# An attention and expert kernel whose first expert tiles are drawn up in two stages instead of one

## The edit

The first stage keeps 8 tiles from two batches (`EARLIEST`). A second stage (`MORE`) takes 4 more from the counts of three batches, and may be loaded once batch 2 is scattered. The last stage has 13 tiles instead of 17, and 14 stay between. The table of the first stage moves ahead in attention's last unit, the new one stands where it stood. The last batch's back is laid out one diagonal per third of a tile (10 thirds instead of 8), and its route is packed: the choices in two thirds, all scatters and the counts in one. Loads are issued four tiles ahead throughout.

```diff
-FIRST, LAST = 8, 17
+EARLIEST, MORE, LAST = 8, 4, 13
+FIRST = EARLIEST + MORE
...
-LATE = 2
...
-    "first_tiles": (1.35, 1.4),
+    "first_tiles": (1.021, 1.022),
+    "more_tiles": (1.35, 1.4),
...
 def back_steps(tiles):
 
     kinds = ("z_rows", "z_cols", "out_rows", "norm2", None, "h2_cols", "router")
-    return [(kinds[n - j], t) for n in range(len(tiles) - 1 + len(kinds)) for j, t in enumerate(tiles)
-            if 0 <= n - j < len(kinds) and kinds[n - j]]
+    return [[(kinds[n - j], t) for j, t in enumerate(tiles) if 0 <= n - j < len(kinds) and kinds[n - j]]
+            for n in range(len(tiles) - 1 + len(kinds))]
...
                     spread(s, WHEN["first_tiles"], [("counts", 0), ("table", 0, 0), ("table", 0, 1)])
+                    spread(s, WHEN["more_tiles"], [("counts", 1), ("table", 1, 0), ("table", 1, 1), ("table", 1, 2)])
...
-    back = back_steps(range(b * TT, (b + 1) * TT))
-    route = [[("gate", b)], [("choose", b, 0)], [("choose", b, 1)], [("choose", b, 2)], [("choose", b, 3), ("rank", b)],
-             scatters(b)[:TT], [("counts", 1)], scatters(b)[TT:] + [("fill",)]]
-    route += [[("table", stage, part)] for stage in (1, 2) for part in range(5 - 2 * stage + stage // 2)]
-    beside = [back[n:n + 3] for n in range(0, len(back), 3)] + route
+    route = [[("gate", b)], [("choose", b, 0), ("choose", b, 1)], [("choose", b, 2), ("choose", b, 3)], [("rank", b)],
+             scatters(b) + [("counts", 2)], [("table", 2, 0), ("fill",)], [("table", 2, 1)], [("table", 2, 2)],
+             [("table", 3, 0)], [("table", 3, 1)]]
+    beside = back_steps(range(b * TT, (b + 1) * TT)) + route
...
 def loads_at(tile):
 
-    def at(k):
-        return max(0, k - AHEAD if k < FIRST else max(k - AHEAD, FIRST - LATE))
-
-    return [k for k in range(TILES) if at(k) == tile]
+    return [k for k in range(TILES) if max(0, k - AHEAD) == tile]
...
             def load_rows(k):
+                if k == EARLIEST:
+                    sp.wait_ge(table_ready, 2)
+                    for i in range(TT):
+                        sp.wait_ge(scattered[i], 16 * 2 * (B - 1))
                 if k == FIRST:
 
-                    sp.wait_ge(table_ready, 2)
+                    sp.wait_ge(table_ready, 3)
                     for i in range(TT):
                         sp.wait_ge(scattered[i], 16 * 2 * B)
                     sp.wait_ge(filled, 16 * E)
                     sp.wait_ge(null_stored, 16)
...
+                elif (stage, part) == (1, 0):
+                    prefix(ntile[:, :])
+                    share(took_more[:, :], ntile[:, :], MORE)
+                    own(dve.tensor_tensor(took_both[:, :], took[:, :], took_more[:, :], ALU.add))
+                elif (stage, part) == (1, 1):
+                    passed(MORE, took_more[:, :], took[:, :])
+                elif (stage, part) == (1, 2):
+                    entries(EARLIEST, MORE, took[:, :])
```

More of the change, by code:

```diff
@@ L49 @@
 TILES = 2 * N // P + E - 1
-FIRST, LAST = 8, 17
+EARLIEST, MORE, LAST = 8, 4, 13
+FIRST = EARLIEST + MORE
 MIDDLE = TILES - FIRST - LAST
 DIRECT = FIRST + MIDDLE
-assert FIRST * P <= 2 * (N - 2 * T) - E * (P - 1)
+assert EARLIEST * P <= 2 * (N - 2 * T) - E * (P - 1) and FIRST * P <= 2 * (N - T) - E * (P - 1)
 assert (FIRST + LAST - 1) * P < 2 * N - E * (P - 1)
@@ L155, in attention_steps @@
             if b < B - 2:
-                spread(s, "back", back_steps((first, first + 1)))
+                spread(s, "back", sum(back_steps((first, first + 1)), []))
             elif half == 0:
-                spread(s, WHEN["back_2"], back_steps(range(first, first + TT)))
+                spread(s, WHEN["back_2"], sum(back_steps(range(first, first + TT)), []))
         if s == 4:
@@ L375, in build @@
         took = sb("took", [1, E])
+        took_more = sb("took_more", [1, E])
+        took_both = sb("took_both", [1, E])
         took_last = sb("took_last", [1, E])
@@ L539, in load_rows @@
                 if k == DIRECT:
-                    sp.wait_ge(table_ready, 3)
+                    sp.wait_ge(table_ready, 4)
                 if k >= XG_RING:
@@ L924, in _ @@
                     k = key[1] + 2
[L925 to L928, removed]
+                    if k in (EARLIEST, FIRST, DIRECT):
+                        act.wait_ge(table_ready, 2 + (EARLIEST, FIRST, DIRECT).index(k))
                     e = act.value_load(table[0:1, 0, k:k + 1], min_val=0, max_val=E - 1)
@@ L1159, in _ @@
                 elif kind == "counts":
-                    b = (1, B - 1)[key[1]]
+                    b = key[1] + 1
                     pe.wait_ge(chosen_ready, b + 1)
@@ L1270, in count_tiles @@
                                           tile_no[:, 0:E].unsqueeze(1).to_broadcast(wide), ALU.is_ge))
-                else:
+                if stage == 2:
                     own(dve.tensor_tensor(fill_f[:, :], misc[0:1, 0:E], base_e[0:1, :], ALU.add))
                 dve.tensor_copy(count_f[:, :], misc[0:1, 0:E]).then_inc(dve_evac, 1)
-                if stage == 1:
+                if stage == 2:
                     dve.tensor_copy(fill_i[:, :], fill_f[:, :]).then_inc(fill_ready, 1)
@@ L1277, in count_tiles @@
                 whole_tiles(ntile[:, :])
-                if stage == 1:
-                    own(dve.tensor_tensor(ntile[:, :], ntile[:, :], took[:, :], ALU.subtract))
+                if stage >= 1:
+                    own(dve.tensor_tensor(ntile[:, :], ntile[:, :], (took, took_both)[stage - 1][:, :], ALU.subtract))
             def fill_table(stage, part):
                 if (stage, part) == (0, 0):
-                    passed(FIRST, ntile[:, :])
-                    share(took[:, :], ntile[:, :], FIRST)
+                    passed(EARLIEST, ntile[:, :])
+                    share(took[:, :], ntile[:, :], EARLIEST)
                 elif (stage, part) == (0, 1):
-                    entries(0, FIRST)
+                    entries(0, EARLIEST)
                 elif (stage, part) == (1, 0):
                     prefix(ntile[:, :])
+                    share(took_more[:, :], ntile[:, :], MORE)
[4 more added lines that the diff above has]
+                    entries(EARLIEST, MORE, took[:, :])
+                elif (stage, part) == (2, 0):
+                    prefix(ntile[:, :])
                     share(took_last[:, :], ntile[:, :], LAST)
-                    own(dve.tensor_tensor(skipped[:, :], took[:, :], took_last[:, :], ALU.add))
+                    own(dve.tensor_tensor(skipped[:, :], took_both[:, :], took_last[:, :], ALU.add))
                     own(dve.tensor_scalar(count_f[:, :], count_f[:, :], float(P - 1), None, ALU.add))
-                elif (stage, part) == (1, 1):
+                elif (stage, part) == (2, 1):
                     whole_tiles(nmiddle[:, :])
@@ L1297, in fill_table @@
                     passed(MIDDLE, nmiddle[:, :], skipped[:, :])
-                elif (stage, part) == (1, 2):
+                elif (stage, part) == (2, 2):
                     entries(FIRST, MIDDLE, skipped[:, :])
-                elif (stage, part) == (2, 0):
-                    passed(LAST, took_last[:, :], took[:, :])
+                elif (stage, part) == (3, 0):
+                    passed(LAST, took_last[:, :], took_both[:, :])
                 else:
-                    entries(DIRECT, LAST, took[:, :])
+                    entries(DIRECT, LAST, took_both[:, :])
             def rows_out(k):
```

## The program it belongs to

```python
h = _layernorm(x, axis=-1) * (1 + ca) + sa
x = x + ga * _L0_attn_ref(h, Wq, Wk, Wv, Wo)          # 16 heads of 16, causal
h = _layernorm(x, axis=-1) * (1 + cb) + sb
# the experts:
probs = softmax(h @ gate_w)
topk_vals, topk_idx = top_k(probs, 2)
combine = einsum('tke,tk->te', one_hot(topk_idx, 8), topk_vals)
gate = silu(einsum('td,edf->etf', h, w1)); up = einsum('td,edf->etf', h, w3)
y = einsum('te,etd->td', combine, einsum('etf,efd->etd', gate * up, w2))
x = x + gb * y
```

## Where the time went without the edit

| | before |
|---|---|
| time, median of 3 (us) | 526.94 |
| profiled execution: time / span (us) | 528.28 / 526.5 |
| PE busy over the span | 480.3 us, 91% |
| DVE / ACT / POOL busy | 53% / 48% / 42% |
| PE busy in 335 to 340 us | 0.68 of 5.00 us |
| granted clock in 340 to 345 us | 0.66 |
| PE busy in 350 to 510 us | all of it |

### Profiler output for the unedited kernel

One profiled execution on the slowest core, in us unless ns is written; L12 is line 12 of the kernel. 1 busy time (PEld: TensorE's weight loads), 2 busy tenths in 40 slices (PEclk: granted clock), 3 DMA queues, 4 the chain that ended last, 5 costly groups with the idle time before them and its releaser, 6 DMA issues.

```text
span 526.5 us, 9998 instructions
## 1 busy us (share of the span) xinstructions
PE 480.3 (91%) x3410; PEld 352.3 (67%) x3410; DVE 280.8 (53%) x795; ACT 255.1 (48%) x417; POOL 219.0 (42%) x240
## 2 busy tenths in 40 slices
PE   6988899999998989899778988699999999999994
PEld 4343534465544655355438878699999999999993
DVE  3676678668887677778344536623222222222221
ACT  3332556754684546755772463235444454444420
POOL 7150211213520664164363726553544542555432
PEclk8887999999999989899996999999999999999999
DMA  8690428633340624359592223654444446554422
GB/s 281 188 246 8 121 62 251 199 102 80 107 121 3 203 73 134 80 184 373 192 339 60 62 42 93 150 90 72 73 74 77 65 78 190 87 90 79 68 34 30
DMA packets 40548, 63.98 MB, mean 122 GB/s; under 512 B 4647, under 2 KB 31471, under 8 KB 38931
## 3 DMA queue, kind: packets, MB, share of 16 engines
q1 hardware_dynamic: 31475, 48.87, 31.1%
q0 software_dynamic: 9024, 14.47, 15.6%
HBM read 44.05 MB, written 21.38 MB: 124 GB/s over the span
## 4 chain that ended last, share of the span: by engine, by line
PE 67%; DVE 12%; DMA 9%; issue 4%; ACT 3%; SPq 3%; POOL 1%; DVEq 0%; ACTq 0%; POOLq 0%
PE mx L991 26%; PE st L1001 12%; PE misc L1045 5%; PE mx L1066 5%; PE pv L1115 4%; DVE mx L1405 3%; PE st L1098 3%; DMA arena<-w 2%; DMA arena<-split_dram 2%; PE misc L1137 2%; PE misc L1037 2%; PE st L983 2%; DMA split_dram<-arena 2%; DVE row_max L1409 2%; DMA arena<-wk 1%
## 5 line engine op out<-in xcount | busy, mean ns | idle before, releaser
L991 PE MATMUL mx<-arena 128*128 128x128 f32 x1248 | 156.2, 280 | 1.0 <-DVE arena L1310 1.0
L991 PEld LDWEIGHTS mx<-arena 128*128 128x128 f32 x1248 | 152.4, 196 | 3.2 <-DVE arena L1310 1.3
L894 ACT ACTIVATE arena<-st 128x512 f32<-128x512 f32 (+1 forms) x176 | 92.4, 555 | 52.0 <-PE st L1102 50.8
L931 ACT ACTIVATE arena<-arena 128x2048 f32 x37 | 70.7, 1912 | 65.1 <-PE mx L991 61.5
L1405 DVE CUSTOM_DVE_ANT_0 mx<-mx,max_mask 128x384 f32<-128x384 f32 (+1 forms) x128 | 78.3, 636 | 12.2 <-PE mx L1066 11.8
L1066 PE MATMUL mx<-arena 96*128 96x128 bf16 (+3 forms) x256 | 66.0, 314 | 12.1 <-DVE row_max L1405 5.4
L1001 PE MATMUL st<-arena 128*128 x312 | 74.0, 380 | 1.3 <-DVE arena L1332 0.9
L1098 PE MATMUL st<-arena 99*128 99x512 bf16 (+3 forms) x256 | 62.8, 305 | 0.5 <-ACT arena L894 0.3
L1001 PEld LDWEIGHTS st<-arena 128*128 128x128 f32 x312 | 56.3, 190 | 7.8 <-issue 1.7
L758 POOL DMA_INDIRECT sum_dram<-arena x22 | 35.0, 1589 | 52.2 <-DVE arena L1332 47.9
L1316 DVE TENSOR_TENSOR arena<-arena,mx 128x512 f32<-128x512 f32 x39 | 26.8, 688 | 55.5 <-PE mx L991 55.5
(11 more groups left out here) (189 smaller groups left out, 582.0 us busy)
## 6 DMA issues: line engine op xcount, KB each, us to landing
arena<-w SPq DMA_DIRECT2D x24, 512.0 KB, 8.2
arena<-split_dram SPq DMA_DIRECT2D x16, 384.0 KB, 5.4
split_dram<-arena SPq DMA_DIRECT2D x14, 384.0 KB, 2.5
arena<-routed_dram SPq DMA_DIRECT2D x39, 129.5 KB, 2.1
arena<-split_dram SPq DMA_DIRECT2D x16, 256.0 KB, 5.2
arena<-split_dram SPq DMA_DIRECT2D x16, 128.0 KB, 5.6
arena<-x SPq DMA_DIRECT2D x3, 512.0 KB, 8.3
arena<-wmod SPq DMA_DIRECT2D x3, 512.0 KB, 6.4
```

Source lines behind the costliest of these rows:

```text
L894: act.activation(probs[k][:, h0:h0 + nh, :], src, ACT.Exp).then_inc(exp_done, 1)
L931: act.activation(up_w[k % 2].rearrange("p c j f -> p (c j f)"), arena[:, bass.ds(e * WCOLS, W2)], ACT.Copy).then_inc(up_w_ready, 1)
L991: ins = pe.matmul(bank[:, i * P:(i + 1) * P], up_w[k % 2][:, which, j, i * P:(i + 1) * P], xg_cols[k % 2][:, j, :], start=(i == 0 and j == ...
```

## Expected

TensorE was taken to set the time, running tile after tile without a gap behind tile 8, so losses ahead move the end one for one. Sum: 526.94 - 6.5 (hole) - 1.2 (layout) = 519.2 us, range 516.5 to 521.7.

## Measured

The edit saved 1.3% of the run time.

The changed kernel took 521.5 us (median of 4 runs, 519.11 to 523.3) against 526.9 us (4 runs, 526.65 to 527.79), a ratio of 0.987 with a 95% interval of 0.983 to 0.991. It is faster, by 5.4 us where 7.7 were forecast. Its profiled execution took 522.33 us, with a span of 520.6 us.

A forecast was written before the change was run, and what follows sets the result against it.

The forecast's parts named there:

- the hole before tile 8: TensorE between the gate multiplications of tiles 7 and 8: 12.04 us would become 5.52, a gain of 6.5 us.
- The last batch's rows had time enough: At tile 12, whose rows are turned some four tiles later than tile 8's: about 15 us to spare.
- the shorter last stage and the later copy: Copy to the output moves four tiles later, still a dozen tiles before the end, where only GpSimd waits; no cost counted.
- the extra counts, table and shares are small VectorE work ahead of the tiles, off the path: VectorE ahead of the tiles: the added small work was claimed off the path, with no time counted for it.
- The layout's 1.2 us: Last batch's back and route: diagonals separate a transpose (0.90 us) and ranks (1.55 us) from awaited results; half of 2.45 us counted.

## Afterwards

### Why the direction was right and the time too low

**Main cause of the gain: the hole before tile 8 is closed.** The forecast was that loads of tiles 8 to 11 no longer wait for the last batch's scatters, worth 12.04 - 5.52 = 6.5 us. The step from tile 7's to tile 8's gate multiplications went from 12.04 to 5.51 us in the profiles, 6.5 us less. It took 5.5 us in each kernel with the new stages, whatever its layout and table, and 12.1 and 13.7 us in two kernels that kept the old stages. With the new stages and nothing else the kernel took 518.32 us, beside 526.73 us for the kernel before. That is 8.4 us and more than the hole; in its profile the seven tiles ahead of tile 7 (tiles 0 to 6) also took 4.0 us less (53.38 instead of 57.37), at a granted clock of 1.00 from 275 to 285 us where the kernel before had 0.55 and 0.50.

**The last batch's rows had time enough, as forecast.** No wait for rows came back at tile 12: its rows are asked for at 347.85 and turned at 358.25 us, 10.4 us later. And the stretch from tile 8's start to the end is 180.7 us before and after: the shorter last stage and the later copy cost nothing.

**The step that failed: "the extra counts, table and shares are small VectorE work ahead of the tiles, off the path".** The work is small, but its place was not looked at. The first table went ahead of batch 2's choices on VectorE, from 255.72 to 259.5 us, and TensorE, which comes to that batch's ranks in the middle of its scores, waited 4.52 us there instead of 0.88. The stretch from batch 2's gate to the first tile took 23.17 us instead of 19.09, 4.1 us more. Of these 3.6 us are the longer wait itself. With the table behind the ranks, and all else as changed, the wait was 0.89 us, the stretch 18.72 us, and the kernel took 516.87 us. The term was missing from the sum. With it, and with the 1.2 us that the forecast gave to the new layout left out, the sum is 526.9 - 6.5 + 4.1 = 524.5 us. The changed kernel took 524.4 us when it was run again ten times on another chip, but with runs from 518.49 to 525.23 us that close a match is partly chance.

The 521.5 us of the first measurement lie 0.2 us inside the upper end of the forecast range, 521.7, and that is luck too, at least in the profile: ahead of all changed code it was 5.2 us in front at the first value sum, with a granted clock of 0.97 over the first 50 us instead of 0.86, and of that lead 2.24 us were left where the changed code begins. From there to tile 8 the changed kernel gained 3.6 us, not 5.4.

The Trainium skill, in "PSUM — Partial Sum Buffer", section "Engine vs sequencer instructions", says that VectorE's queue is strictly first in, first out, and that matmuls start and complete in program order. By that rule neither the choices nor the scores could pass what stood ahead of them, and the trace agrees: the choices begin at 259.42, behind the table's last row at 259.34, and no score runs during the 4.52 us.

**The layout's 1.2 us came out as a number and not as a cause.** The forecast took it as half of two waits, 0.90 us for a transpose and 1.55 us for the last batch's ranks. The first went, and so did one of 1.91 us ahead of the router that was not counted. But the second grew to 2.70 us, and 1.76 us came up between a transpose and the multiplication behind it. Added up, TensorE's waits between the gate multiplications of tiles 0 and 8, without those for the rows of a tile, are 5.8 us before and 5.9 us after. That the ranks now stand three thirds behind the gate instead of four is the likely reason of the longer wait; it was not tested by itself. Behind the 2.70 us half speed followed in all four profiles with the new layout (a granted clock of 0.83 over the ten us that hold or follow it), and behind the 1.55 us it did in none of the four with the old.

The seven tiles took 1.17 us less in the profile all the same, because the kernel before met half speed in its first tiles (granted clock 0.55 and 0.50 from 275 to 285 us) and the changed one only later and for less time (0.66 from 285 to 290, 0.66 from 320 to 325). The layout alone moved nothing: 527.28 us beside 527.27. From batch 2's gate to tile 8 it cost 0.6 and 1.2 us with the new stages and saved 0.3 us with the old, each in single profiles. In the kernel with the layout alone the seven tiles took 2.8 us less, and the step from tile 7 to 8 was 1.7 us longer (13.74 against 12.04): an earlier arrival at a gap is swallowed where the gap's end does not come earlier by as much.

**What stays open** is how much of the table's cost reaches the end. Put ahead in the kernel before, the table gave the same wait (4.51 us) and no change of time (527.06 us in ten runs beside 527.27): the profile shows the 4.3 us up to tile 0 and 4.0 us given back in the seven tiles, which ran at full speed where the profile of before had half. With the new stages nothing was given back in the profiles. With the table ahead, the stretch from batch 2's gate to tile 8 was 5.4 us longer in the old layout (83.72 against 78.36) and 5.9 us longer in the new one (84.88 against 78.93). The measured times agree in direction: the two kernels that have the table behind took 516.87 and 518.32 us, those that have it ahead 520.93, 521.5 and 524.4. On one chip each, the pairs stand 4.1 us (520.93 and 516.87) and 6.1 us apart (524.4 and 518.32), though in both the layout differs too, and each kernel's runs spread by several us.

### What to carry to other kernels

Before small work is called off the path, look at what stands behind it in its own engine's order, and who waits for that: 3.6 us of one-partition operations went ahead of the choices that TensorE needed next. Compute a table late enough to be out of their way, and early enough for the first transfer that reads it: behind the ranks this one made the rows of tile 0 come 1.0 to 1.2 us late with the new stages, where ahead of the choices it cost 3.6 us. A place in between was not tried. Where a hole is ended by data from another engine, shortening the work ahead of it gains nothing (2.8 us less ahead of it, 527.28 us beside 527.27); give the engine other work for that time, as the new stages do with four tiles.

### What the runs showed of the hardware that was not expected

**Half speed came behind idle time, but the length of the wait did not decide it alone.** In all four profiles with the 4.5 us wait half speed followed it: a granted clock from 265 to 270 us of 0.56 in the changed kernel, 0.53 when it was run again, 0.55 in the kernel before with its first table moved ahead, and 0.60 in the changed kernel with the old layout of back and route. Behind the short wait of 0.9 us it stayed at 1.00 in three of four profiles; in the kernel before with the new layout alone it fell to 0.59 and 0.55 in the four us from 261 to 265, right behind the wait. Behind the 1.9 us wait ahead of the router in the old layout it fell in one of four (0.83 from 300 to 310 us). And half speed stood in the first tiles of the kernel before and not in those of the kernel with the new stages alone, though TensorE was idle just ahead of the gate multiplications of tile 0 in both (1.03 and 1.82 us). The Trainium skill, in "TensorE: Matmul & The Clock Gate", Part 1, says that the clock is gated between two levels by how busy TensorE has lately been, and that how long a kernel runs cold varies from run to run. The profiles agree: the sixteen gate multiplications of a tile take 1.95 us at full speed and took 3.78 us in tile 0 of the kernel before, in a window with a granted clock of 0.55. The changed kernel had 0.97 over its first 50 us in one run and 0.86 in another.

**The first 50 us set part of the result.** In eight profiles the same instructions reached the first value sum at 72.8 to 78.1 us, with a granted clock of 0.86 to 0.97 up to 50 us. The kernel before, within 1.2 us in four runs on the first visit, ranged from 521.63 to 530.4 us in 19 runs on another. Differences of 2 us between kernels of different visits are therefore read here from stretches of the profile.
